# Third norm's squares on VectorE, two roots moved, router products by fours and a two-bit top-k

## The chip, the cores and the metric

One Trainium2 chip; the same program runs on its 8 cores, each on its own 4 of the 32 images' results. The metric is device time of the slowest core, in microseconds (us). TensorE does the matrix products and leaves them in PSUM; VectorE (DVE), ScalarE (ACT) and GpSimd (POOL) do the elementwise work; SyncE (SP) issues most transfers. Semaphores, set and awaited in the program, order the engines.

## The reference, cut to what matters

A two-layer vision tower on 32 images of 1025 tokens (a class token and 1024 patches) with 64 channels:

```python
h = patch_embedding(x) + pos;  h = concat([cls, h], axis=1)
h = h + gate(layernorm(h))                 # group norm of width 1: only its bias is left
w = layernorm(h) @ wr + br                 # router weight of each token
sel = top_k(w, 512 of 1025)[:511]          # per image
h = h + layernorm(h) + where(sel, (gelu(layernorm(h) @ w1 + b1) @ w2 + b2) * w, 0)
h = h + rnn(layernorm(h))                  # tanh recurrence over the 32 images
h = h + attention_and_experts(h)           # last layer, 4 images per core
```

A layer norm needs each token's mean square of the centred channels and the reciprocal root of it.

## The kernel before, in words

`front_phase` (L128) holds everything up to the recurrence and does it for all 32 images on each core, since the recurrence runs through the images; `back_phase` does attention and experts for 4 images a core and is not touched. An image is a tile of 128 x 2 x 257: 64 channels in each half of the partitions, four chunks of 257 tokens. Each engine has one list of instructions, written out by hand in the order in which they are to run.

**Norms.** There are three (n = 0, 1, 2). For each image the squares go into one of four shared buffers `sq` (`square` on ScalarE, L244; `square_early` on GpSimd, L250). `sums` (L268) adds them over the channels for four images at a time, into a PSUM tile that holds a group of 16 images; a new group of buffers is free when the sum is done. `take` (L277) copies a group's sums out, `root` (L282, L284) makes the reciprocal root by Ln and Exp, whose table must be loaded, `cut3` (L293 to L299, VectorE) splits it into three bf16 parts. `spread_it` (L315, L322) brings an image's roots to all its channels by a product into PSUM (a *spread*), and `scale` (L338; L335 for n = 2) multiplies the image by it.

**Stages.** (1) Embedding, with norm 0. (2) The gate: per image `gate`, a Silu on ScalarE, `gated_out` into one PSUM tile, and VectorE's `add_y` (L762) into the stream; squares of norm 1 on GpSimd, sums every fourth image, and the root of group 0 of norm 1 after image 26 (`ROOT_AT`, L653 to L655) with its cut on VectorE. (3) Before the MLP: 32 spreads and scalings of norm 1, with the router's products between them in pairs of images (`router_pair`, L499, by `PAIRS_AT`), the root row (`router_root`, L509) and the cut of group 1. GpSimd adds the normalised image to the stream (L728) for 20 images. (4) The MLP: per image four `widen` (L537), four Gelu (L675), four `narrow` (L553) and a last copy (L687), eight turns of TensorE. Between turns, by slot number, stand the totals of the top-k (`top_total`, L366). (5) The recurrence: tanh over the images, with norm 2.

**Top-k.** VectorE finds the 511th weight of each image bit by bit: count the tokens above a candidate (L826), have TensorE add the counts of the image's rows, keep the bit or not (L827), form the next candidate (L829, L832); 31 bits, 34 totals with the sign, the strict count and the ties, one every 3.5 turns. Then VectorE adds the remaining 12 images of the normalised stream (L854), the weights go out to DRAM and come back broadcast per image (L395, L403), and VectorE weighs each MLP output (`weigh`, L851) and adds it (`end`, L860).

**Third norm.** While the MLP is still running, from round 20 on, the four own images are centred (`centre_own`), squares are made by GpSimd (even images) and ScalarE (odd, by `SQUARE_AT`) and summed by `SUM_AT`. After the last copy (L687) come the table load (L689), the root of group 0, its cut, the first spread (L97 in the helper `mm2`), the last sum, and the second root, while the recurrence starts.

## Time and profile before

| | |
|---|---|
| two runs | 797.36 and 801.87 us, median 799.62 |
| profiled execution | 798.4 us; span of its slowest core 796.6 |
| spans of the 8 cores | 787.7 to 796.6 us |
| granted TensorE clock | 0.937 to 0.946 |
| busy: TensorE, VectorE, ScalarE, GpSimd | 689.4, 544.6, 397.5, 155.1 us |

The span is from the first to the last instruction of the slowest core; the execution's own time is 1.8 us longer. Times of day in the text are microseconds from the span's start. Busy shares are averages over stages with different limits. A granted clock of 1 is full speed.

### The profile page before, as it was taken

To read this page: it belongs to the slowest core of one execution; us is meant where nothing else is said; L and a number is where in the kernel's file an instruction comes from. 1 tells how busy PE (TensorE), PEld (TensorE's weight loads), DVE (VectorE), ACT (ScalarE), POOL (GpSimd) and SP (SyncE) were. 2 spreads that over 40 slices of the span, in tenths; PEclk is the share of its full clock that TensorE was granted. 3 is DMA by queue.
4 is the path that set the end of the run, shared out by engine and by line. 5 is a ranking of instruction groups with operands and counts; after the bars stand their busy time and mean duration, and the time that the engine had idled before them with its cause. 6 is when DMAs were issued, how large, how long until landed. Compare 5 with 4: busy or idle time off the path is not lost. (4 is left out here: it accounts for less than half of the span.)

```text
span 796.6 us, 20199 instructions; the slowest of 8 cores (787.7 to 796.6 us)
## 1 busy us (share of the span) xinstructions
PE 689.4 (87%) x8414; PEld 397.7 (50%) x8414; DVE 544.6 (68%) x1043; ACT 397.5 (50%) x671; POOL 155.1 (19%) x128
## 2 busy tenths in 40 slices
PE   5987986989999996995765899899989779899997
PEld 4653442657775662443543445444444355455553
DVE  1576756765577944653667688778854759988886
ACT  2444335148887985785531344454447553333332
POOL 0001552930001540004166111212113200000000
PEclk9998999989999997998886799999989899999999
DMA  7530000000006520005159040400000000000000
GB/s 202 140 103 1 2 2 2 1 2 3 3 16 187 161 75 1 2 2 143 59 98 131 2 63 1 61 2 1 2 1 1 2 1 3 16 2 16 2 15 15
DMA packets 18682, 30.69 MB, mean 39 GB/s; under 512 B 6078, under 2 KB 7872, under 8 KB 18464
## 3 DMA queue, kind: packets, MB, share of 16 engines
q1 hardware_dynamic: 18016, 28.35, 15.3%
q8 instruction: 67, 1.10, 0.6%
q10 hardware_dynamic: 576, 1.05, 0.4%
q14 instruction: 23, 0.19, 0.1%
HBM read 25.78 MB, written 3.55 MB: 37 GB/s over the span
## 5 line engine op out<-in xcount | busy, mean ns | idle before, releaser
L1658 DVE TENSOR_REDUCE mx<-pair 114x1 f32<-114x456 f32 (+3 forms) x188 | 108.2, 606 | 31.2 <-PE pair L1500 16.6
L1639 ACT ACTIVATE prob<-pair 128x684 f32<-128x684 f32 (+5 forms) x144 | 82.1, 597 | 81.6 <-PE pair L1549 58.7
L675 ACT ACTIVATE gelu_out<-front_ps,b 128x514 f32<-128x514 f32 x128 | 82.1, 689 | 43.8 <-issue 25.9
L1779 PE MATMUL pair<-HN,ex_w 64*64 64x257 f32 x1408 | 100.0, 398 | 2.1 <-DVE ex_hu L1896 1.6
L1865 ACT ACTIVATE sq<-pair 128x514 f32<-128x514 f32 x88 | 52.9, 601 | 96.1 <-PE pair L1779 96.1
L250 POOL TENSOR_TENSOR sq<-HC 128x514 f32<-128x514 f32 x42 | 52.8, 1278 | 209.4 <-ACT HC L350 162.4
L1497 PE MATMUL pair<-k_stack,q_stack 96*114 96x456 bf16 (+3 forms) x240 | 75.7, 352 | 14.1 <-DVE mx L1658 6.9
L537 PE MATMUL front_ps<-XN,w 64*64 64x257 f32 x1024 | 74.1, 392 | 0.5 <-DVE XN L338 0.5
L1896 DVE TENSOR_TENSOR ex_hu<-sq,pair 128x514 f32<-128x514 f32 x88 | 60.6, 688 | 15.1 <-PE pair L1779 10.0
L1779 PEld LDWEIGHTS pair<-HN,ex_w 64*64 64x64 f32 x1408 | 48.0, 136 | 44.4 <-DVE ex_hu L1896 30.5
L1546 PE MATMUL pair<-q_stack,k_stack 98*128 98x342 bf16 (+8 forms) x288 | 60.7, 283 | 7.8 <-ACT prob L1639 3.1
L1908 DVE TENSOR_TENSOR ex_hu<-ex_hu,pair 128x514 f32<-128x514 f32 x88 | 60.8, 691 | 6.3 <-PE pair L1779 3.6
L553 PE MATMUL front_ps<-gelu_out,w2c 64*64 64x257 f32 x896 | 61.4, 383 | 0.1
L1798 PE MATMUL pair<-ex_hu,ex_w 64*64 64x257 f32 x704 | 55.2, 383 | 5.6 <-DVE ex_out L1885 5.4
L1497 PEld LDWEIGHTS pair<-k_stack,q_stack 96*114 96x114 bf16 x240 | 32.4, 140 | 52.4 <-DVE mx L1658 38.2
L338 DVE TENSOR_TENSOR XN<-HC,front_ps 128x514 f32<-128x514 f32 x64 | 42.0, 686 | 19.5 <-PE front_ps L97 9.9
L537 PEld LDWEIGHTS front_ps<-XN,w 64*64 64x64 f32 x1024 | 42.1, 136 | 15.4 <-ACT gelu_out L675 3.2
L1563 PE MATMUL pair<-prob,v 128*32 128x342 f32 (+8 forms) x576 | 48.0, 406 | 0.0
L244 ACT ACTIVATE sq<-HC 128x514 f32<-128x514 f32 x54 | 31.4, 626 | 23.2 <-PE front_ps L268 22.5
L1757 POOL TENSOR_TENSOR lden<-two,lden 128x342 f32<-128x342 f32 x12 | 10.9, 912 | 157.4 <-DVE lden L1722 157.4
L553 PEld LDWEIGHTS front_ps<-gelu_out,w2c 64*64 64x64 f32 x896 | 33.6, 132 | 15.6 <-ACT XN L687 6.1
L1546 PEld LDWEIGHTS pair<-q_stack,k_stack 98*128 98x128 bf16 (+1 forms) x288 | 27.0, 103 | 27.2 <-ACT prob L1639 9.8
(229 smaller groups left out, 1240.3 us busy)
## 6 DMA issues: line engine op xcount, KB each, us to landing
gelu_out<-in_patches SPq DMA_DIRECT2D x16, 393.5 KB
silu_sel_hid<-sel_rows SPq DMA_DIRECT2D x32, 128.5 KB, 3.2
sel<-sel_rows SPq DMA_DIRECT2D x32, 128.5 KB, 3.4
q_stack<-parts_d SPq DMA_DIRECT2D x24, 128.5 KB, 4.5
parts_d<-part SPq DMA_DIRECT2D x12, 192.8 KB, 8.7
k_stack<-parts_d SPq DMA_DIRECT2D x24, 64.2 KB, 4.7
ex_w<-in_ex_w SPq DMA_DIRECT2D x2, 704.0 KB, 7.0
out<-ex_out ACTq DMA_DIRECT2D x4, 257.0 KB, 2.7
```

The lines of the kernel that those rows point to most:

```text
L537: last = nc.tensor.matmul(S[n % 2][rows(z), h, 0:CH], w1[rows(h), 128 * m + 64 * z:128 * m + 64 * z + 64], XN[rows(h), i, q, :], start=Tru ...
L553: last = nc.tensor.matmul(S[2][rows(h), q, 0:CH], (w2 if own(x) else w2c)[rows(z), m, :], gelu_out[rows(z), x % 2, m, q, h, :], start=turn ...
L675: nc.scalar.activation(gelu_out[:, i % 2, m, q, :, :], S[(4 * i + k) % 2][:, :, 0:CH], ACT.Gelu_apprx_tanh, bias=b1[:, m:m + 1]).then_inc( ...
L1497: last = nc.tensor.matmul(to, Q[g][0:HD * NT, h, TB * t:TB * t + TB], K[g][0:HD * NT, h // 2, s:s + w], start=True, stop=not edge)
L1546: last = nc.tensor.matmul(slot[0:m, z, 0:w], K[i % 3][:, kv, SB * s:SB * s + m], Q[i % 3][:, 2 * kv + z, t0:t0 + w], start=True, stop=not ...
L1639: nc.scalar.activation(prob[(u // 2) % 3][0:m, 2 * kv:2 * kv + 2, 0:w], ps[n % 2][0:m, :, 0:w], ACT.Exp, scale=0.25).then_inc(expd, 1)
L1658: nc.vector.tensor_reduce(out, places[(NU * x + n) % len(places)][0:TB, 0:nh * w].rearrange("p (h n) -> p h n", h=nh), axis=AX.X, op=ALU.m ...
L1779: last = nc.tensor.matmul(out[64 * c:64 * c + 64, h, 0:CH], w[64 * h:64 * h + k, 128 * t + 64 * c:128 * t + 64 * c + 64], x[64 * h:64 * h ...
L1798: last = nc.tensor.matmul(yp[64 * h:64 * h + 64, q, 0:CH], w2[64 * z:64 * z + 64, t, :], hu[2 * (tile % 3) + q][64 * z:64 * z + 64, h, :], ...
L1865: nc.scalar.activation(sl[n % 2][:], gp[:, :, 0:CH], ACT.Silu).then_inc(silu_done, 1)
L1896: nc.vector.tensor_tensor(buf[:], sl[n % 2][:], up[:, :, 0:CH], ALU.mult).then_inc(gated, 1)
L1908: nc.vector.tensor_tensor(buf[:], buf[:], wp[:, :, 0:CH], ALU.mult).then_inc(weighted, 1)
```

## The change

- **Third norm's squares** go into `XN`, the buffers of normalised images that the MLP has finished with, each image its own; 18 on VectorE, each following its image's `end`, and 14 on ScalarE (`SQUARE_AT`). GpSimd makes none. `SUM_AT` has its sums at rounds 21, 23, 24, 25, 27, 29, 31.
- **First root of norm 2** and its table load stand ahead of the MLP's last copy; its cut is in two halves around the last `weigh` and `end`.
- **Gate stage:** the root of group 0 stands behind image 20, its sums are issued in two halves on successive images, and the first ten spreads and scalings of norm 1 follow in the stage's last ten images.
- **Router** products by four images in four groups of columns, in another order with the 22 remaining spreads (`BETWEEN`), into another PSUM tile. GpSimd adds 16 images, VectorE 16.
- **Top-k** by two bits a step: three candidates, three counts, one total of three columns, a maximum; 19 totals, by `TOP_SLOT`. The ends of rows are masked by a tile `limit`, loaded, in place of memsets. The weights' rows lie so that four stores in place of eight take them out. Tiles `limit` and `codes` are loaded in the third batch of constants.

Cut to its core (indentation as in the file):

```diff
+++ after.py
...
 CENTRE_AT = 20
-SUM_AT = [21, 23, 24, 26, 28, 30, 31]
-SQUARE_AT = {21: (1, 3), 22: (5,), 23: (7,), 24: (9, 11), 25: (13,), 26: (15,), 27: (17,), 28: (19,), 29: (21,), 30: (23,),
-             31: (25, 27)}
-PAIRS_AT = {4: 2, 7: 2, 9: 4, 12: 2, 15: 2, 18: 2, 21: 2}
-ROW_ROOT_AT = 9
+SUM_AT = [21, 23, 24, 25, 27, 29, 31]
+SQUARE_AT = {CENTRE_AT: (None, 0, 1, 2), 21: (3,), 22: (7,), 23: (11,), 24: (15,), 26: (19,), 28: (23,), 30: (27,)}
+HALF = GROUP + 4
+EARLY_SCALES = B - HALF - 2
+BETWEEN = (("w", 2), ("s", 2), ("v", 1), ("w", 2), ("s", 4), ("w", 2), ("r", 1), ("s", 3), ("w", 1), ("s", 3), ("w", 1), ("s", 10))
 NSEL = 4
-NXP = 20
+NXP = 16
 BITS = 31
-NSTEP = BITS + 3
-TOP_END = 2 + 6 + 1 + 3 * BITS - 1 + 1 + 2 + 5 + 2 + 2
+PAIRS = BITS // 2
+NSTEP = 1 + 1 + PAIRS + 2
+TOP_SLOT = [TOP_AT + 3.5 * n if n < 2 else TOP_AT + 7 + 5.8 * (n - 2) if n < NSTEP - 2 else TOP_AT + 7 + 5.8 * PAIRS + 4 * (n - NSTEP + 2)
+            for n in range(NSTEP)]
+TOP_END = 3 + 5 + 1 + 3 * PAIRS + 8
 
...
+        def on_vector(r):
+            return BO <= r < B - TILES_ and r % TILES_ < TILES_ - 1
+
         def square(act, r, n):
+            if n == 2:
+                if own(r):
+                    act.wait_ge(copied[2], r + 1)
+                else:
+                    act.wait_ge(ended, r + 1)
+                nc.scalar.activation(XN[:, r, :, :], HC[:, r, :, :], ACT.Square).then_inc(squared_late[2], 1)
+                return
...
+        def sums(pe, k, n, halves=range(2)):
+
+            if 0 not in halves:
+                pass
+            elif n == 2:
+                pe.wait_ge(squared_late[2], sum(not on_vector(r) for r in range(TILES_ * k + TILES_)))
+                if k >= 1:
+                    pe.wait_ge(squared[2], sum(on_vector(r) for r in range(TILES_ * k + TILES_)))
             elif TILES_ * k < LATE[n]:
                 pe.wait_ge(squared[n], TILES_ * k + TILES_)
...
-            for q in range(2):
+            for q in halves:
                 for j in range(TILES_):
                     last = nc.tensor.matmul(S[3][32 * j:32 * j + 32, q, 0:CH], average[:, s, :],
-                                            sq[(TILES_ * k + j) % NSQ][:, q, :], start=s == 0, stop=s == GROUP // TILES_ - 1)
-            last.then_inc(summed[n], 1)
+                                            XN[:, TILES_ * k + j, q, :] if n == 2 else sq[(TILES_ * k + j) % NSQ][:, q, :], start=s == 0, stop=s == GROUP // TILES_ - 1)
+            if 1 in halves:
+                last.then_inc(summed[n], 1)
...
-            if n == 2 and m < LEAD:
+            if n == 2 and m < LEAD or n == 1 and m < EARLY_SCALES:
                 return S[2], 1
-            return S[(2, m % 3, 2 + m % 2)[n]], (1, 3, 2)[n]
+            if n == 1 and m < GROUP:
+                return S[m % 2], 2
+            if n == 1:
+                return S[(0, 1, 3)[(m - GROUP) % 3]], 2 if m < GROUP + 3 else 3
+            return S[(2, 0, 2 + m % 2)[n]], (1, 3, 2)[n]
...
                 pe.wait_ge(normed[n], m - deep + 1)
-            if n == 1 or m < B - LAG + AHEAD:
+            elif n == 1:
+                pe.wait_ge(normed[0], B)
+            if n == 1 and m == GROUP + 2:
+                pe.wait_ge(var_taken[1], 2)
+            if (EARLY_SCALES <= m if n == 1 else m < B - LAG + AHEAD):
...
                 sp.wait_ge(top, TOP_END)
-                to = sel_rows.rearrange("(i z) c n -> z c i n", z=2)
-                for z in range(2):
-                    for piece in range(4):
-                        p = 64 * z + 16 * (piece ^ 1)
-                        sp.dma_start(to[z, piece], wts[p:p + 16, :]).then_inc(sel_out, 16)
-                sp.wait_ge(sel_out, 16 * 8)
+                to = sel_rows.rearrange("(i j) c n -> j c i n", j=TILES_)
+                for j in range(TILES_):
+                    sp.dma_start(to[j], wts[32 * j:32 * j + 32, :]).then_inc(sel_out, 16)
+                sp.wait_ge(sel_out, 16 * TILES_)
                 halves = sel_rows.rearrange("i (h q) n -> i h q n", h=2)
                 sp.wait_ge(y_ready, B)
                 for i in range(B):
...
-                        sums(pe, (r - 7) // 4, 1)
+                        sums(pe, (r - 7) // 4, 1, [0])
+                    if r % 4 == 0 and r >= 8:
+                        sums(pe, (r - 8) // 4, 1, [1])
+                    if HALF + 2 <= r < B:
+                        spread_it(pe, r - HALF - 2, 1, r - HALF - 2)
...
+                def router_four(k):
 
                     for q in range(2):
-                        at = 31 - 16 * (1 - q) - j
-                        for z in range(2):
-                            last = nc.tensor.matmul(S[3][rows(z), 0, 0:CH], wr[:, at:at + 64], HC[:, 2 * j + z, q, :],
-                                                    start=j == 0 and q == 0, stop=j == B // 2 - 1 and q == 1)
-                    last.then_inc(w_pairs, 1)
+                        at = 15 - 8 * q - k
+                        for j in range(TILES_):
+                            last = nc.tensor.matmul(S[2][32 * j:32 * j + 32, 0, 0:CH], wr[:, at:at + 32], HC[:, TILES_ * k + j, q, :],
+                                                    start=k == 0 and q == 0, stop=k == B // TILES_ - 1 and q == 1)
+                    last.then_inc(w_fours, 1)
...
+                pe.wait_ge(in3, 16 * len(third))
+                pe.wait_ge(normed[1], EARLY_SCALES)
+                four, m = 0, EARLY_SCALES
+                for kind, count_ in BETWEEN:
+                    for _ in range(count_):
+                        if kind == "w":
+                            router_four(four)
+                            four += 1
+                        elif kind == "s":
+                            spread_it(pe, m, 1, m)
+                            m += 1
+                        elif kind == "v":
+                            sums(pe, B // TILES_ - 1, 1)
+                        else:
+                            router_root()
...
                     if n < 2:
-                        pe.wait_ge(normed[1], B - 1 + n)
+                        pe.wait_ge(normed[1], B)
...
                         pe.wait_ge(mlp_read, x)
+                    elif turn == 0:
+                        pe.wait_ge(top, 2)
...
-                        if step < NSTEP and 2 * (8 * i + at) >= 2 * TOP_AT + 7 * step:
+                        if step < NSTEP and 8 * i + at >= TOP_SLOT[step]:
                             top_total(pe, step)
                             step += 1
...
-                    if r == GROUP + 4:
+                    if r == HALF:
                         take(act, 0, 1)
-                    if r == ROOT_AT:
                         act.preload_act_table_set("natural_log_exp_and_others")
                         root(act, 0, 1)
                         act.preload_act_table_set("silu_and_others")
...
-                            if 1 <= k <= len(SQUARE_AT.get(i, ())):
-                                square(act, SQUARE_AT[i][k - 1], 2)
+                        if k < len(SQUARE_AT.get(i, ())) and SQUARE_AT[i][k] is not None:
+                            square(act, SQUARE_AT[i][k], 2)
+                    if i == B:
+                        act.preload_act_table_set("natural_log_exp_and_others")
+                        root(act, 0, 2)
...
-                act.preload_act_table_set("natural_log_exp_and_others")
-                root(act, 0, 2)
...
-                    pool.wait_ge(w_pairs, i // 2 + 1)
+                    pool.wait_ge(w_fours, i // TILES_ + 1)
                     nc.gpsimd.tensor_tensor(stream(i), stream(i), XN[:, i, :, :], op=ALU.add).then_inc(x_added, 1)
 
-                for r in range(0, LATE[2], 2):
-                    square_early(pool, r, 2)
...
-                    if i == ROOT_AT:
+                    if i == HALF + 1:
+                        dve.wait_ge(in3, 16 * len(third))
+                        nc.vector.tensor_copy(cst["ident16"], cst["ident"][:])
+                        nc.vector.tensor_tensor(bih[:], bih[:], bhh[:], ALU.add).then_inc(set_up, 1)
+                        dve.wait_ge(set_up, 2)
+                        nc.vector.tensor_scalar(keepb[:], keep[:], bih[:, 0:1], None, ALU.mult).then_inc(set_up, 1)
                         cut3(dve, 0, 1)
...
+                    if HALF + 2 <= i < B:
+                        scale(dve, i - HALF - 2, 1, i - HALF - 2)
+
+
+                for i in range(EARLY_SCALES, B):
+                    if i == GROUP:
+                        cut3(dve, 1, 1)
                     scale(dve, i, 1, i)
-                    if i == WLAG:
...
+                then(v.scalar_tensor_tensor(wts[:], wts[:], br[:, 0:1], limit[:], ALU.add, ALU.min))
+                one, all3 = total[:, 0:1], count[:, 0:1]
+                counting(0, v.tensor_scalar(mask, wts[:], 0.0, None, ALU.is_ge, ALU.add, accum_out=all3))
...
+                for n in range(PAIRS):
+                    now, after = state[n % 2], state[(n + 1) % 2]
+                    then(v.tensor_tensor(cand[:], codes[:, 3 * n:3 * n + 3], now[:, 0:1].broadcast_to([128, 3]), ALU.bitwise_or))
+                    for k in range(3):
+                        last = v.tensor_scalar((mask, eq, run)[k], u, cand[:, k:k + 1].bitcast(F32), None, ALU.is_ge, ALU.add,
+                                               accum_out=count[:, k:k + 1])
+                    counting(2 + n, last)
+                    then(v.scalar_tensor_tensor(now[:, 1:4].bitcast(F32), total, least[:, 0:1], cand[:].bitcast(F32), ALU.is_ge, ALU.mult))
+                    then(v.tensor_reduce(after[:, 0:1].bitcast(F32), now[:].bitcast(F32), axis=AX.X, op=ALU.max))
...
+                def square_ended(r):
+
+                    dve.wait_ge(ended, r + 1)
+                    nc.vector.tensor_tensor(XN[:, r, :, :], HC[:, r, :, :], HC[:, r, :, :], ALU.mult).then_inc(squared[2], 1)
+
+                for i in range(B - 1):
+                    weigh(i)
                     if i >= 1:
                         end(i - 1)
-                cut3(dve, 0, 2)
+                    if i >= 2 and on_vector(i - 2):
+                        square_ended(i - 2)
+                end(B - 2)
+                cut3(dve, 0, 2, [0, 1])
+                weigh(B - 1)
+                end(B - 1)
+                cut3(dve, 0, 2, [2, 3])
```

## Rows read from the trace of the kernel before

**Rows 1.** By stretch: per engine busy us (instructions), then TensorE's granted clock, DMA share, GB/s.
```profile
127.00:135.00 8.00, 6.57 (x80) 3.13 (x80) 3.15 (x5) 1.91 (x4) 2.08 (x2) 0.79 0.00 0
136.20:166.30 30.10, 27.62 (x216) 15.73 (x216) 24.85 (x39) 5.33 (x7) 25.91 (x20) 0.97 0.00 1
166.30:303.60 137.30, 135.25 (x2312) 90.65 (x2312) 90.01 (x254) 110.59 (x179) 23.77 (x15) 0.98 0.23 65
303.60:314.70 11.10, 5.02 (x30) 1.72 (x32) 5.66 (x9) 7.84 (x13) 0.00 (x0) 0.69 0.01 2
```

**Rows 2.** VectorE in order of time, gate stage: start us, us, operation, [idle before, releaser].
```profile
105.92 0.75 DVE L762 SCALAR_TENSOR_TENSOR HC<-front_ps,attn_bc,HC 128x514 f32<-128x514 f32 x1 [0.23 <-PE front_ps L439]
...
107.55 0.75 DVE L762 SCALAR_TENSOR_TENSOR HC<-front_ps,attn_bc,HC 128x514 f32<-128x514 f32 x1 [0.27 <-PE front_ps L439]
...
109.97 0.75 DVE L762 SCALAR_TENSOR_TENSOR HC<-front_ps,attn_bc,HC 128x514 f32<-128x514 f32 x1
...
120.12 0.75 DVE L762 SCALAR_TENSOR_TENSOR HC<-front_ps,attn_bc,HC 128x514 f32<-128x514 f32 x1 [0.87 <-PE front_ps L439]
122.62 0.43 DVE L293 CAST rstd_part<-rstd 128x514 bf16<-128x514 f32 x1 [1.74 <-ACT rstd L284]
...
126.39 0.74 DVE L762 SCALAR_TENSOR_TENSOR HC<-front_ps,attn_bc,HC 128x514 f32<-128x514 f32 x1
```

**Rows 3.** In order of time, before the MLP: three lines of TensorE, then three of VectorE.
```profile
133.68 1.08 PE L268 MATMUL front_ps<-sq,average 128*32 128x257 f32 x16
...
144.25 3.70 PE L499 MATMUL front_ps<-HC,wr 128*64 128x257 f32 x32
...
149.72 0.83 PE L97 MATMUL front_ps<-rstd_thirds,pick 128*128 128x257 bf16 x6
...
142.68 0.51 DVE L293 CAST rstd_part<-rstd 128x514 bf16<-128x514 f32 x1
...
147.89 1.88 DVE L338 TENSOR_TENSOR XN<-HC,front_ps 128x514 f32<-128x514 f32 x3
...
160.79 6.09 DVE L338 TENSOR_TENSOR XN<-HC,front_ps 128x514 f32<-128x514 f32 x10 [0.77 <-PE front_ps L97]
```

**Rows 4.** ScalarE in order of time, MLP stage: the last copy of images 0, 14, 18, 19, 30.
```profile
175.09 0.69 ACT L687 ACTIVATE XN<-front_ps,b 128x514 f32<-128x514 f32 x1 [0.18 <-PE front_ps L553]
...
228.91 0.69 ACT L687 ACTIVATE XN<-front_ps,b2c 128x514 f32<-128x514 f32 x1
...
243.48 0.69 ACT L687 ACTIVATE XN<-front_ps,b2c 128x514 f32<-128x514 f32 x1
...
252.76 0.69 ACT L687 ACTIVATE XN<-front_ps,b2c 128x514 f32<-128x514 f32 x1 [0.46 <-PE front_ps L553]
...
299.84 0.70 ACT L687 ACTIVATE XN<-front_ps,b2c 128x514 f32<-128x514 f32 x1
```

**Rows 5.** VectorE by line and shape: xcount, busy us, mean ns, idle before and its releaser.
```profile
L826 DVE TENSOR_SCALAR_CACHE_REDUCE rstd<-rstd,top_cand 128x257 f32<-128x257 f32 x31 | 14.9, 481 | 1.1
...
L827 DVE TENSOR_SCALAR top_kept<-front_ps,top_least,top_cand 128x1 f32<-128x1 f32 x31 | 8.6, 278 | 18.8 <-PE front_ps L366 18.8
...
L1670 DVE TENSOR_REDUCE mx<-mx 114x4 f32<-114x12 f32 x4 | 0.6, 155 | 0.0
```

**Rows 6.** VectorE in order of time, end of the top-k and first weighing.
```profile
229.12 0.43 DVE L844 TENSOR_TENSOR token_w<-rstd_rest,token_w 128x257 f32<-128x257 f32 x1
...
240.36 0.69 DVE L851 TENSOR_TENSOR XN<-XN,silu_sel_hid 128x514 f32<-128x514 f32 x1 [3.43 <-DMA silu_sel_hid<-sel_rows]
```

**Rows 7.** All engines in order of time, from the MLP's last copy to the recurrence.
```profile
302.94 0.69 ACT L687 ACTIVATE XN<-front_ps,b2c 128x514 f32<-128x514 f32 x1 [2.40 <-PE front_ps L553]
...
306.27 0.43 DVE L293 CAST rstd_part<-rstd 128x514 bf16<-128x514 f32 x1 [0.71 <-ACT rstd L284]
...
308.90 0.59 PE L97 MATMUL front_ps<-rstd_thirds,pick 128*128 128x257 bf16 x2 [6.03 <-DVE rstd_thirds L299]
...
309.42 1.94 PE L268 MATMUL front_ps<-sq,average 128*32 128x257 f32 x16
```

More of the change, by code:

```diff
@@ L364, in top_total @@
             pe.wait_ge(top_in, n + 1)
+            wide = 3 if 2 <= n < 2 + PAIRS else 1
             for k in range(2):
[L366 to L367 removed]
+                last = nc.tensor.matmul(total[rows(k), 0:wide], (before if n == NSTEP - 1 else same)[rows(k), rows(k)],
+                                        run[rows(k), CH - 1:CH] if n == NSTEP - 1 else count[rows(k), 0:wide], start=True, stop=True)
             last.then_inc(counted, 1)
@@ L840, in _ @@
-                then(v.tensor_copy(offs[:], total))
+                counting(3 + PAIRS, v.tensor_tensor_scan(run, eq, eq, 0.0, ALU.add, ALU.max))
+                then(v.tensor_copy(offs[:], one))
                 then(v.tensor_scalar(ge, run, offs[:, 0:1], need[:, 0:1], ALU.add, ALU.is_le))
```

104 lines of the change are left out of this document (32 added, 72 removed).

## The prediction

> **What bounds the kernel now.** I read the page first; its shares (the table above) name TensorE, but a share of the whole says little here, so the second view cuts the span where the code changes stage. The diff touches only the front phase, whose work ends near 361 us; everything after is kept, and I carry it over. The gate stage ends at 136.2, the rebuilding of normalised images before the MLP takes 30.1 us, the MLP 137.3, and the seam to the recurrence 11.1, at a clock of only 0.69 [rows 1]. In each I then looked for the wait that ends last.
>
> In the gate stage VectorE adds one image every 1.63 us; an interval that holds a sum of squares takes 2.42 (107.55 to 109.97). The root of group 0, made after image 26, opens a hole of 6.27 us between two adds (120.12 to 126.39), of which 3.77 pass from the start of the cut of that root to the add behind it [rows 2]. In the stage before the MLP TensorE is busy 27.6 of 30.1 us [rows 1], alternating spreads with router products, until the last ten images go at VectorE's 0.61 us each [rows 3]. In the MLP ScalarE's last copy of an image shows the pace: 14 images in 53.82 us (3.84 each) beside the top-k, then 4 in 14.57 (3.64 each), then 11 in 47.08 (4.28 each) with sums and squares [rows 4]. At the seam the last copy starts at 302.94, the first cut at 306.27, and TensorE gets its first spread at 308.90 [rows 7].
>
> **The change part by part**, against the profiled execution: 798.4 us, span 796.6 and 1.8 around it; the median of the two runs shown is 1.2 higher.
>
> *Gate stage.* Each sum is split over two images. A whole one takes TensorE 1.08 us [rows 3] and lengthens its interval by 0.79 [rows 2], so 0.29 is covered; a half (0.54) then shows 0.25, two of them 0.50. Four sums stand beside spreads before image 20: 4 x 0.29 = **-1.2**. After image 22 ten spreads and scalings join. VectorE then has an add and a scaling in each interval, as it already has up to image 20, where the interval is the same 1.63; TensorE too. I cost them at nothing; uncovered they are ten times 0.61 us of VectorE, which no row supports. The root moves from image 26 to 20. It still needs both table loads, now with the 0.6 us copy of the sums directly ahead, but one more image passes before the hole, and the cut runs as GpSimd's four squares end rather than in their midst: 2.6 us as at the seam (306.27 to 308.90) instead of 3.77. I take the hole 1.0 shorter (bounds 0 and 2.3). Queued behind the cut's wait are the next add and scaling, and GpSimd's next squares behind that add. The three small set-up operations of VectorE, moved ahead of the cut, pass while it waits for the root. After the hole the clock is down, 0.79 over 8 us [rows 1]; the images there now carry spreads and half sums: +1.0 (bounds 0 and 2). The last half sum comes later, about 1.4 us, delaying ScalarE's last four squares and the second root; that is consumed in the next stage. Gate: **-1.2** (-3.5 to +1).
>
> *Before the MLP.* 16 router pairs become 8 fours. Four pairs take 3.70 us (0.93 each), and eight products that are spread over four column groups, as a four is, take 1.08 with their end: the sum [rows 3]. I take 1.0 a four: TensorE saves some 7 us here, and ten spreads (three take 0.83) are gone. But VectorE has its own list. It waits for two fours and a spread (2.4), scales two images (1.2), waits for the sum and two more fours (2.2), scales four (2.4), cuts group 1, scales sixteen (0.4 wait, then 9.8). The cut takes 5.2 us (142.68 to 147.89) under GpSimd's adds, which run here after the change too (twenty took 25.9 us, so sixteen from the first four on end near 22 us) [rows 1, 3]. The second root, about 5.8 us after the stage's start by ScalarE's four squares, table load, copy and two passes, is ready before that cut. Sum 23.6; with gaps 24.2 against 30.1: **-5.9**. Counting TensorE alone would give 30.1 - 7 - 2.8 = 20.3, -9.8, and that is the far end; the near one is -1, where VectorE's two early waits double. The Trainium skill, TensorEngine Tiling (Array Packing), section PSUM Bottleneck, warns that faster tiled products can leave the copies out of PSUM as the limit; by that rule the stage is priced by VectorE, -5.9 and not -9.8. No run yet shows a four.
>
> *Top-k.* 34 steps become 19. The 34 cost (3.84 - 3.64) x 16 images = 3.3 us. A two-bit step on VectorE is, from rows: wait for the total 0.38, keep 0.28, the small maximum 0.16, the or of the codes about as much, three counts at 0.48, some gaps: 2.5 [rows 5]. The slots lie 5.8 turns apart; a turn is 3.64/8 = 0.455, so 2.64 on average, but three of the fifteen gaps are 5 turns (2.27), each stalling TensorE by 0.25; with some 0.08 a step for the issue, 2.3. **-1.0** (-2 to +1, the lower end being the 19/34 share with no stall). The four mask memsets become part of the next operation, a saving VectorE alone sees. The last total is at slot 106 instead of 124: 18 x 0.48 = 9 us earlier. GpSimd now adds 16 images, VectorE the other 16 (four more, 2.4 us), and 4 instead of 8 row stores go ahead of the selection loads on SP. Before, 11.2 us lay between the top-k's last step at 229.12 and the first weighing at 240.36, which waited for those loads [rows 6]; VectorE's adds (9.8) now end about as they land. So the weighings start some 10 us earlier within the MLP.
>
> *Third norm's squares.* GpSimd's 14 go; VectorE takes 18, ScalarE 14 instead of 18. An image costs VectorE two operations at 0.61, and 1.66 with its share of squares. The top-k ended 63.2 us into the MLP (229.5 - 166.3); 10 earlier, and 9.8 of adds behind it, the weighings start near 64, their first two paced by the loads to 66. So image 12 is ended at 84 and image 16 at 91, while ScalarE asks for them in rounds 23 and 24, about 95.5 and 99.5 (252.76 plus two and three rounds of 4.28, less 166.3, and one activation) [rows 4, 6]. VectorE meets the MLP's front near image 25. So nothing waits, and squares into spent image buffers no longer wait for the four shared ones. ScalarE's rounds with two squares and a sum become single: I take 1.3 off the 4.28 pace's excess of 7.0 [rows 4], less 0.4 for three squares in round 20, whose copies alternate with TensorE: **-0.9** (-3 to +2).
>
> *Seam.* Table load and root (2.6: from the last copy's end, 303.63, to the first cut, 306.27) now pass in the 2.4 us in which ScalarE waited for the last image; its copy moves by 0.2. The cut starts at about 303.1, gives way to the last weighing and end after two of four steps, and closes at 306.9, so the spread comes at 306.95 instead of 308.90; the last square is done before it [rows 7]. All that follows hangs on that spread: **-1.9** (-4 if the clock falls less, -1). What is late next is the second root.
>
> *Two more loads* on SP, about 0.5 us each between patch loads in the first stage: later patches wait for buffers anyway; 0, at most +1.
>
> Sum: -1.2 - 5.9 - 1.0 - 0.9 - 1.9 = **-10.9**; 798.4 - 10.9 = 787.5, and 0.6 for the median being higher: **788**.
>
> **The rivals.** *The clock falls before the MLP.* TensorE will be busy some 17 of 24 us there; after waits of 2 us each in the hole of the gate stage it fell to 0.79. At the lower level everything ahead of the cut doubles: VectorE's waits of 4.6 count twice, and spreads with fours between them become dearer than the scalings they feed, another 1: +5.6, **793.5**. Against it: the second stage's last 6 us ran spreads alone, at 0.97 overall. The Trainium skill, TensorE: Matmul & The Clock Gate, says under Why this matters for your kernels that gaps in TensorE's work bring the half clock back; by that rule the time is 793.5, and the row of the gate's hole agrees.
>
> *The two-bit step is too long (the slower side).* TensorE's order is fixed, so each total it has to wait for stops the MLP. The three counts, the maximum and the or hang on each other. The gain is used up from 2.64 + 10.9/15 = 3.37 us a step; at 3.7 it is 15 x 1.06 = 16 more: **804**. Every piece of the step but the maximum's exact form has a row near, so this is weak.
>
> *VectorE falls behind in the MLP.* If the weighings start no earlier, squares for sums that now stand a round earlier (27 for 28, 29 for 30) are late by up to one round, with ScalarE and so the activations behind the wait: +5, **793**. For it: 18 squares more on VectorE; against: 11 us of slack at image 12.
>
> *More than counted.* If the clock holds over the shorter seam (its sum took 1.94, against 1.08 in the gate stage) [rows 3, 7] and after the gate's hole, another 5: **782.5**.
>
> *It doesn't do what it says:* the root ahead of the last copy only pushes that copy by as much; then 790, inside the range.
>
> **How the numbers follow.** Forecast (784 to 792) 0.56, clock 0.15, late VectorE 0.08, more than counted 0.17, long steps 0.04. Two per cent, about what a measurement of this kernel can tell from no change, is 16 us: below 783.6 lies the fourth rival, above 815.6 almost nothing; I leave 0.03 there, for long steps at their worst. The range leaves out the long steps and the ends of the second and fourth cases: 781 to 795.
>
> **What would show it.** Before the MLP: about 24 us from last add to first widening, VectorE waiting twice ahead of its cut. Top-k: keep-to-keep at or below 2.64. Weighings from about 64 us after the first widening. Seam: 4 us from last copy to spread. Clock near 1 in all but hole and seam. Wrong if the stage before the MLP stays over 28 us, or rounds of the MLP exceed 5 us.

## Result: 791.2 us, a gain of 1%; two of the six terms missed, each by over 2 us

The changed kernel takes 791.18 us (median of 14 runs, 785.49 to 797.99); the kernel before, beside it, 797.36 (13 runs). The ratio is 0.9895, 95% interval 0.9871 to 0.9919: 8.4 us less (6.2 by the medians), where 10.9 were worked out. The forecast of 788 lay 3.2 us under the measured median, which is inside the stated range of 781 to 795. The change is real, since the interval leaves out 1, but under 2%.

The page after: spans of the eight cores from 778.3 to 786.9 us (profiled run 788.73), then busy time by engine, and TensorE's busy tenths and clock in 40 slices.

```profile
span 786.9 us, 20064 instructions; the slowest of 8 cores (778.3 to 786.9 us)
PE 688.0 (87%) x8374; PEld 391.5 (50%) x8374; DVE 547.4 (70%) x1044; ACT 396.5 (50%) x667; POOL 126.7 (16%) x110
...
PE   6887979789999997995766999999989779899997
...
PEclk9998999989999998998875999999986799999999
```

The shares tell little, as before. The windows by stretch do: stretches as in [rows 1], the columns too; the last runs from the last copy's start to the recurrence's first product.

```profile
136.20:163.30 27.10, 19.68 (x204) 9.31 (x198) 20.03 (x28) 6.63 (x9) 21.10 (x16) 0.93 0.00 1
163.30:300.80 137.50, 135.17 (x2252) 88.56 (x2252) 93.81 (x255) 111.37 (x178) 0.00 (x0) 0.98 0.21 65
300.80:307.20 6.40, 2.35 (x18) 0.74 (x18) 4.36 (x7) 2.86 (x6) 0.00 (x0) 0.65 0.00 0
```

Before the MLP TensorE's busy time fell from 27.6 to 19.7 us, at a lower clock than before (0.93, was 0.97). The stage shrank by half as much: this window starts with the last add, which [rows 1]'s 30.1 leaves out, and counted from the start of the last add both times it went from 30.9 to 27.1. The MLP did not shrink.

The time of a run is that of the slowest of eight cores, and the work behind the last h product, which no edit touches, scatters by up to 11 us between cores. So every kernel has two more measures: the median over its eight cores of each stage's length (first add to last add; to the first widening; to the last copy's start; to the first recurrence product; to the last h product), from its one profile, and the mean of the eight cores' spans, averaged over the runs (standard error 0.2 to 0.9 us). Runs in which one half of the chip was disturbed are left out; they were two of e1's four and two of e5's, and for e1 no ratio is on record. "Sum" adds the five stages.

| kernel | gate | before MLP | MLP | seam | recurrence | sum | mean span | ratio to before |
|---|---|---|---|---|---|---|---|---|
| before | 64.2 | 30.9 | 136.45 | 8.4 | 46.55 | 286.5 | 790.4 | 1 |
| changed | 62.9 | 27.1 | 137.25 | 6.5 | 46.4 | 280.2 | 783.0 | 0.9895 |
| e1 squares second | 62.95 | 27.1 | 134.9 | 6.3 | 46.1 | 277.4 | 781.0 | none |
| e2 fours under cut | 63.0 | 24.9 | 136.8 | 6.05 | 46.35 | 277.1 | 779.6 | 0.9873 |
| e3 adds behind cut | 62.7 | 22.8 | 138.1 | 5.8 | 46.5 | 275.9 | 780.5 | 0.9874 |
| e4 root behind copy | 63.05 | 27.15 | 137.25 | 8.4 | 47.85 | 283.7 | 786.7 | 0.9938 |
| e5 one-bit steps | 63.05 | 27.1 | 138.1 | 6.35 | 46.2 | 280.8 | 782.1 | 0.9892 |
| e6 squares on GpSimd | 62.75 | 27.1 | 135.55 | 6.5 | 46.85 | 278.8 | 782.7 | 0.9927 |
| e7 whole sums | 64.2 | 27.5 | 136.6 | 6.05 | 46.3 | 280.7 | 783.9 | 0.9922 |
| e8 e1 + e2 + e3 | 63.0 | 23.8 | 134.9 | 6.45 | 46.05 | 274.2 | 779.6 | 0.9886 |
| e9 e1 + adds behind keys | 63.1 | 22.8 | 136.25 | 6.45 | 46.0 | 274.6 | 779.2 | 0.9887 |
| e10 e1 + e2 | 62.7 | 24.9 | 134.2 | 6.45 | 47.7 | 276.0 | 778.6 | 0.9875 |
| e11 changed, again | 62.95 | 27.15 | 137.3 | 6.5 | 46.4 | 280.3 | 783.2 | 0.9923 |

By stage the change brought: gate -1.3, before the MLP -3.8, MLP +0.8, seam -1.9; -6.3 in all, and -7.4 by the mean span. e11, the same kernel profiled once more, agrees with its first profile within 0.1 us in every stage, so a stage's median tells what the ratio of the slowest core can't (0.9895 and 0.9923 for one kernel). Against the kernel before in its own comparison e11's mean span is 6.8 us shorter.

What the five stages leave out does not explain itself. The first stage, which got the two more loads, averages 70.7 us over the cores in both profiles, but single cores of the 13 profiles lie between 68 and 78, so the sixth term of the sum (0, at most +1) is not resolved. The work behind the last h product averages 434.8 us over the cores in the one profile of the kernel before and 430.2 to 432.1 in the twelve others; why is open.

A stage's median can also move in a kernel whose edit lies elsewhere. The MLP's first piece, from the first widening to the first copy, takes 8.3 us before, 8.9 in the changed kernel, 8.4 in e2, 8.2 in e7 and 8.3 in e10. TensorE starts the MLP at its lower level (granted clock 0.50 from 163.34 to 169.12 in the changed kernel's profile). Products at half speed go on for 2.5 to 5.5 us before, 5.0 to 5.8 in the changed kernel. A difference of 0.7 us in an MLP median is therefore no effect of an edit until the copies show it: copies 0 to 14 and 14 to 30 take 52.9 and 72.2 us on all eight cores of the changed kernel, of e2 and of e7.

**The gate stage's hole,** VectorE and TensorE in order of time (start us, us, engine, operation, [idle before, releaser]):

```profile
111.82 0.75 DVE L795 SCALAR_TENSOR_TENSOR HC<-front_ps,attn_bc,HC 128x514 f32<-128x514 f32 x1 [0.87 <-PE front_ps L465]
...
115.89 1.13 PE L457 MATMUL front_ps<-XN,wg 64*64 64x257 f32 x8 [4.13 <-ACT silu_sel_hid L682]
...
117.94 0.75 DVE L795 SCALAR_TENSOR_TENSOR HC<-front_ps,attn_bc,HC 128x514 f32<-128x514 f32 x1 [0.75 <-PE front_ps L465]
```

6.12 us from add to add, with TensorE idle for 4.13, where [rows 2] has 6.27. What ends the hole is another wait than before. There the add followed the cut at once; here the cut is done at 117.18 and the add waits 0.75 more for TensorE, which waited for the Silu behind ScalarE's second table load and then ran its products at half speed (eight in 1.13 us, where the full clock takes 0.66).

**Before the MLP,** the same view.

```profile
144.36 1.95 PE L529 MATMUL front_ps<-HC,wr 128*32 128x257 f32 x32
145.07 0.97 DVE L311 CAST rstd_part<-rstd 128x514 bf16<-128x514 f32 x1
...
149.17 1.64 DVE L317 SCALAR_TENSOR_TENSOR rstd_thirds<-rstd_part,less,rstd_rest 128x514 bf16<-128x514 bf16 x1
150.87 0.62 PE L97 MATMUL front_ps<-rstd_thirds,pick 128*128 128x257 bf16 x4 [2.63 <-DVE rstd_thirds L317]
151.30 1.91 DVE L364 TENSOR_TENSOR XN<-HC,front_ps 128x514 f32<-128x514 f32 x3 [0.49 <-PE front_ps L97]
152.41 1.84 PE L529 MATMUL front_ps<-HC,wr 128*32 128x257 f32 x16
154.83 1.89 DVE L364 TENSOR_TENSOR XN<-HC,front_ps 128x514 f32<-128x514 f32 x3 [1.62 <-PE front_ps L97]
157.19 6.09 DVE L364 TENSOR_TENSOR XN<-HC,front_ps 128x514 f32<-128x514 f32 x10 [0.48 <-PE front_ps L97]
```

Two fours, 32 products, take 1.95 us: a four is 0.97, as taken. From the end of the last add (136.94) to the cut pass 8.1 us (worked out: 8.2), the cut takes 5.75 (5.2), and from its end at 150.81 to 163.28, when the sixteenth image is scaled, 12.5 (10.2). In that last part the four at 152.41 takes 1.84 in place of 0.97, and VectorE waits 1.62 us for the three images behind it. TensorE had waited 2.63 us for the cut. The fall came 1.5 us after it had work again, as the granted clock (the column behind the five engines) shows:

```profile
150.87:152.10 1.23, 0.62 (x5) 0.34 (x6) 0.80 (x2) 0.00 (x0) 1.23 (x2) 1.00 0.00 0
152.40:154.20 1.80, 1.80 (x18) 0.62 (x18) 0.81 (x2) 0.00 (x0) 1.80 (x2) 0.55 0.00 0
```

**The MLP.** Copies 0 to 14 take 52.92 us (53.82 in [rows 4]); the copies of images 19 to 30 start at 248.75 and 297.56, 48.81 us apart where it was 47.08. One round with a sum and a square:

```profile
273.11 0.69 ACT L709 ACTIVATE gelu_out<-front_ps,b 128x514 f32<-128x514 f32 x1 [0.91 <-PE front_ps L570]
...
273.70 0.62 ACT L255 ACTIVATE XN<-HC 128x514 f32<-128x514 f32 x1
...
274.22 0.68 ACT L709 ACTIVATE gelu_out<-front_ps,b 128x514 f32<-128x514 f32 x1
274.79 0.59 ACT L295 ACTIVATE rstd<-front_ps 128x514 f32<-128x514 f32 x1
274.95 0.66 PE L570 MATMUL front_ps<-XN,w 64*64 64x257 f32 x8 [0.17 <-ACT gelu_out L709]
```

ScalarE's square stands between the first and the second Gelu of an image; TensorE's next widening waits for the second. The kernel before has its squares behind the second at the earliest.

**The seam.**

```profile
298.27 1.28 ACT L718 ACT_TABLE_LOAD   x1
299.56 0.63 ACT L300 ACTIVATE rstd<-rstd 128x514 f32<-128x514 f32 x1
300.23 0.63 ACT L302 ACTIVATE rstd<-rstd 128x514 f32<-128x514 f32 x1
300.78 0.69 ACT L724 ACTIVATE XN<-front_ps,b2c 128x514 f32<-128x514 f32 x1
300.89 0.43 DVE L311 CAST rstd_part<-rstd 128x514 bf16<-128x514 f32 x1 [0.71 <-ACT rstd L302]
...
304.85 0.59 PE L97 MATMUL front_ps<-rstd_thirds,pick 128*128 128x257 bf16 x2 [4.14 <-DVE rstd_thirds L317]
```

Table load and root fill the wait of [rows 7], and the spread follows the last copy's start by 4.07 us where it was 5.96.

### The profile page after: what moved, and what is told of

Read it like the earlier page. It is cut to its first block and busy times, and to the rows that moved or that the text cites. A ratio compares the mean times of both kernels' runs of the same rounds, so it can differ in the third digit from the quotient of the medians.

```text
span 786.9 us, 20064 instructions; the slowest of 8 cores (778.3 to 786.9 us)
## 1 busy us (share of the span) xinstructions
PE 688.0 (87%) x8374; PEld 391.5 (50%) x8374; DVE 547.4 (70%) x1044; ACT 396.5 (50%) x667; POOL 126.7 (16%) x110
## 5 line engine op out<-in xcount | busy, mean ns | idle before, releaser
L264 POOL TENSOR_TENSOR sq<-HC 128x514 f32<-128x514 f32 x28 | 28.6, 1048 | 105.3 <-ACT HC L376 81.1
L1408 POOL MEMSET k_stack<- 2x2056 bf16 x3 | 5.4, 1806 | 201.3 <-POOLq L70 201.2
L617 PE MATMUL front_ps<-XN,w_ih 64*64 64x257 f32 x256 | 36.0, 401 | 1.0 <-DVE XN L361 1.0
## 6 DMA issues: line engine op xcount, KB each, us to landing
k_stack<-parts_d SPq DMA_DIRECT2D x24, 64.2 KB, 4.9
```

## The experiments

Every edit is made in the changed kernel; line numbers move by one or two.

**e1: the squares behind the second activation.**

```diff
-SQUARE_AT = {CENTRE_AT: (None, 0, 1, 2), 21: (3,), 22: (7,), ... 30: (27,)}
+SQUARE_AT = {CENTRE_AT: (None, 0, 1, 2), 21: (None, 3), 22: (None, 7), ... 30: (None, 27)}
```

> The changed kernel with ScalarE's squares of rounds 21 to 30 behind the second activation of the round and not behind the first; nothing else is moved. Theory (the square stands between two activations that TensorE feeds back to back, and pushes the next two turns): rounds that hold a square and follow a sum fall from 5.04 to about 4.4 us, the round with a square alone from 4.02 to 3.64, the MLP from 137.3 to about 134, the whole to about 0.985 of the kernel before. Rival (the MLP's second half is long because ScalarE is simply full, or because the sums now read other buffers): the place of the square does not matter, the rounds stay at 5.04 and the whole at 0.989.

MLP 134.9, 2.35 less than the changed kernel and 1.55 less than before; 134 had been expected. Its mean span, from two runs, is 2.0 less. A round with sum and square:

```profile
271.47 1.10 PE L571 MATMUL front_ps<-XN,w 64*64 64x257 f32 x16
272.20 1.27 ACT L710 ACTIVATE gelu_out<-front_ps,b 128x514 f32<-128x514 f32 x2 [0.91 <-PE front_ps L571]
272.39 1.04 PE L589 MATMUL front_ps<-gelu_out,w2c 64*64 64x257 f32 x16
...
273.84 0.64 ACT L256 ACTIVATE XN<-HC 128x514 f32<-128x514 f32 x1
```

The two Gelus are together again, and TensorE goes from widening to narrowing without a wait. Of the five rounds with sum and square that took 5.04 us, four fell to 4.64, what a round with a sum alone takes, and one to 4.90 (about 4.4 had been expected); rounds with a square alone fell from 4.02 to the bare 3.64. Behind the second Gelu a square is free. The square's place, not its number or engine, cost the 2.35 us.

**e6: the third norm's squares as in the kernel before**, GpSimd's fourteen, ScalarE's eighteen, shared buffers, and the old rounds of the sums:

```diff
+                for r in range(0, LATE[2], 2):
+                    square_early(pool, r, 2)
...
-SUM_AT = [21, 23, 24, 25, 27, 29, 31]
+SUM_AT = [21, 23, 24, 26, 28, 30, 31]
```

> The changed kernel with the third norm's squares back in the four shared buffers, even images on GpSimd, odd ones on ScalarE behind the second activation, sums at the old rounds: the title's part alone undone. Theory (the squares on VectorE in themselves give the MLP nothing; they only lost 2.4 us by standing behind the first activation): the MLP goes from 137.3 to about 135.5, better than the changed kernel's, the whole to about 0.987. Rival (moving them off GpSimd does relieve the rounds): the MLP goes to 137.5 or more, the whole to 0.99 or above.

MLP 135.55, 1.7 less than with the change, all of it between copies 14 and 30 (70.5 us, was 72.2, on every core), and 0.9 less than before, as much as copies 0 to 14 gained by the top-k. So the change that its title names first lost 1.7 us; placed as in e1 it gains 0.65 (135.55 to 134.9; 70.5 to 69.7 between copies 14 and 30). In the kernel before, a sum on three cores also waits up to 1.7 us for GpSimd's squares, so that copies 14 to 30 take 70.5 us on the quickest cores and 72.2 on the slowest; in e6, where GpSimd squares the same images, all cores take 70.5. The ratio, 0.9927, shows none of this, and the mean span only 0.3 of it: this kernel's recurrence came out 0.45 longer.

**e2: four fours, not two, under the second root's cut.**

```diff
-BETWEEN = (... ("s", 4), ("w", 2), ("r", 1), ("s", 3), ("w", 1), ("s", 3), ("w", 1), ("s", 10))
+BETWEEN = (... ("s", 4), ("w", 4), ("r", 1), ("s", 16))
```

> The changed kernel with the two fours that stand between the late spreads moved ahead of the root row, so that TensorE has work under the cut of group 1. Theory (TensorE stands for 2.6 us under the cut, comes back at the lower clock, and a four of 1.84 us between the spreads keeps VectorE waiting 1.6 and 0.5): the stage before the MLP falls from 27.1 to about 25 us, no gap over 0.5 us between the sixteen last scalings, the whole to about 0.9865. Rival (the miss of 2 us in this stage is GpSimd's contention with the cut, not the clock): the stage stays at 27 and the whole at 0.989.

24.9 us, 2.2 less: the missing piece of the prediction's largest term.

```profile
146.37 1.64 DVE L317 SCALAR_TENSOR_TENSOR rstd_thirds<-rstd_part,less,rstd_rest 128x514 bf16<-128x514 bf16 x1
148.06 0.62 PE L97 MATMUL front_ps<-rstd_thirds,pick 128*128 128x257 bf16 x4 [0.91 <-DVE rstd_thirds L317]
148.50 9.70 DVE L364 TENSOR_TENSOR XN<-HC,front_ps 128x514 f32<-128x514 f32 x16 [0.49 <-PE front_ps L97]
```

TensorE waits 0.91 instead of 2.63 and VectorE scales its sixteen images in one run of 9.70. The same work, moved under a wait, is worth 2.2 us, by the clock and by the spreads no longer standing behind fours together; e3 tells the two apart.

**e3: GpSimd's sixteen adds wait for the cut.**

```diff
+                    if i == 0:
+                        pool.wait_ge(split[1], 8)
                     pool.wait_ge(normed[1], i + 1)
```

> The changed kernel with GpSimd's sixteen adds begun only when the cut of group 1 is done. Theory (GpSimd's adds hold the cut's four operations up, 5.8 us for what takes 2.4 alone): the cut takes 2.4, the stage before the MLP falls from 27.1 to about 23.5, and since the gap of TensorE under the cut goes too, perhaps 22.5; the adds end 11 us into the MLP, ahead of the copies that need them, the whole goes to about 0.985. Rival (the cut is slow for another reason, or the adds then slow the top-k's first steps and delay the copies): the stage stays above 26, or the MLP grows by what the stage gives.

22.8 us, 4.3 less; the MLP 0.85 longer. Order of TensorE's work as in the changed kernel:

```profile
141.19 0.42 DVE L311 CAST rstd_part<-rstd 128x514 bf16<-128x514 f32 x1
142.91 0.75 DVE L317 SCALAR_TENSOR_TENSOR rstd_thirds<-rstd_part,less,rstd_rest 128x514 bf16<-128x514 bf16 x1
143.74 4.99 POOL L765 TENSOR_TENSOR R<-R,XN 128x514 f32<-128x514 f32 x4 [13.36 <-DVE rstd_thirds L317]
...
145.72 1.08 PE L529 MATMUL front_ps<-HC,wr 128*32 128x257 f32 x16
...
147.17 7.89 DVE L364 TENSOR_TENSOR XN<-HC,front_ps 128x514 f32<-128x514 f32 x13 [0.64 <-PE front_ps L97]
```

The cut takes 2.47 us (141.19 to 143.66) in place of 5.75 beside the adds, and TensorE's wait under it is gone. So the same two fours, still between the same spreads, run at the full clock, 1.08 each, and VectorE waits 0.64 us for the images behind them, where the changed kernel has 1.62 and 0.48. Of these 2.1 us about 1.5 are the clock's and 0.6 the place's; all eight cores show it. The adds now reach into the top-k's start, where operations that read two operands from SBUF are held up: there one takes 1.24 us, normally 0.48, and one of three columns 1.04, normally 0.16.

**e8: e1, e2 and e3 together.**

> The changed kernel with three edits together: squares behind the second activation, both late fours under the cut, GpSimd's adds behind the cut. If they add: gate 62.9, before the MLP 22.8 less what remains of the gap (22 to 22.8), MLP 134.9 with the 0.9 that the late adds cost (135.8), seam 5.8; that is 6 to 7 us under the changed kernel, 0.981 to 0.982 of the kernel before. Rival (the fours under the cut give nothing once the cut is short, and delay the spread after it): before the MLP 23.5 or more, the whole 0.984.

MLP 134.9 in the median as in e1, but 23.8 us before it, 1.0 more than e3 alone: the rival. With four fours under a cut of only 2.5 us the spread stands behind the fours, and VectorE waits 2.69 us for it. And on two of the eight cores (the others 0.72 to 0.76) an early operation of the top-k, on the weights, was held up by GpSimd and took 6.9 us:

```profile
151.41 9.70 DVE L365 TENSOR_TENSOR XN<-HC,front_ps 128x514 f32<-128x514 f32 x16 [2.69 <-PE front_ps L97]
153.73 14.81 POOL L766 TENSOR_TENSOR HC<-HC,XN 128x514 f32<-128x514 f32 x12
161.94 6.88 DVE L844 SCALAR_TENSOR_TENSOR token_w<-token_w,br,limit 128x257 f32<-128x257 f32 x1
```

It ends 0.28 us after GpSimd's last add (168.54), and the MLP of these two cores takes 139.5 us, which the median hides and the time of the slowest core does not. The front is 6.0 us shorter than the changed kernel's by the stages, the mean span 3.4; the ratio expected, 0.981 to 0.982, was missed (0.9886).

**e9: e1, and the adds behind the top-k's keys.**

```diff
+                    if i == 0:
+                        pool.wait_ge(top, 7)
                     pool.wait_ge(normed[1], i + 1)
```

> The squares behind the second activation (as in the run that moved them alone), and GpSimd's sixteen additions of the gate's output held until VectorE has made the top-k's keys, so that they meet neither the cut of the second root nor the first operations of the top-k that read two operands. My theory: the stage from the last addition to the first widening is 22.8 us, as where the additions waited for the cut alone (27.1 in the changed kernel); the MLP 134.9 or a little less, since the operation on the weights that took 6.9 us beside the additions takes 0.5; the last h product comes 6.5 us earlier than in the changed kernel (at 344.2); the ratio to the kernel before is 0.981 if the untouched rest is as long as in the other runs. Rival: the additions, which now start some 10 us later, hold up the last copies of the first images, which wait for them: the MLP is then over 137 us and the gain is under 4.5 us.

22.8 us before the MLP, as expected, but 136.25 for the MLP in the median and 148.5, 143.0 and 140.2 on three cores. My own reason was wrong in one place: the two-bit step has an operation with two operands in SBUF too, of three columns. On the core with 148.5:

```profile
168.59 14.81 POOL L766 TENSOR_TENSOR HC<-HC,XN 128x514 f32<-128x514 f32 x12
171.12 12.31 DVE L857 TENSOR_TENSOR top_cand<-top_codes,top_state 128x3 int32<-128x3 int32 x1
184.80 0.27 PE L395 MATMUL front_ps<-top_count,same_image 64*64 64x3 f32 x2 [11.37 <-DVE rstd L859]
```

An operation of 0.16 us took 12.31, until GpSimd was through, and TensorE, whose order has the total next, stood for 11.37. On the other two its longest was 6.19 and 2.78 us. The stated rival (late adds hold up the last copies) is not what happened.

**e10: e1 and e2 only.**

> The squares behind the second activation and two more router fours under the second root's cut, both as in the runs that made them one by one. If the two gains add up: before the MLP 24.9 us (27.1), MLP 134.9 (137.25), the last h product at 346.2 (350.7), ratio to the kernel before 0.984. Rival: the earlier MLP start gives the top-k's first step less cover and the MLP keeps 1 us more.

24.9 and 134.2 us: both gains (the 0.7 under e1's MLP lie in the piece up to the first copy), and the operation that took 6.9 us in e8 takes 0.49 on every core. The recurrence is 47.7; over the cores it takes 45.7 to 45.8 on three and 47.6 to 47.9 on five. The mean span is the lowest of all, 778.6, but its lead over e9, e8 and e2 (0.6 to 1.0) is little more than the errors of the means. It is 11.4 us below before and 4.6 below the changed kernel in the same comparison (783.2); ratio 0.9875 (0.9844 to 0.9905) against e11's 0.9923 (0.9893 to 0.9952), whose intervals just overlap; 0.984 had been expected. It is the version I would keep.

**e11: the changed kernel again.**

> The changed kernel itself beside the two, on the same chip: the stages as in its own profile (62.9, 27.1, 137.25, 6.5, 46.4) within 0.4 us each, ratio 0.9895. What the stages of this second profile differ by is what one profile can tell; the rest behind the last h product, which no edit touches, may differ by up to 3 us.

As expected in every stage; the ratio 0.9923 instead of 0.9895.

**e4: the root behind the last copy**, its cut in one piece behind the last weighing and end:

```diff
-                    if i == B:
-                        act.preload_act_table_set("natural_log_exp_and_others")
-                        root(act, 0, 2)
...
-                cut3(dve, 0, 2, [0, 1])
                 weigh(B - 1)
                 end(B - 1)
-                cut3(dve, 0, 2, [2, 3])
+                cut3(dve, 0, 2)
```

> The changed kernel with the first root of the third norm and its table load put back behind the MLP's last copy, and the cut in one piece behind the last weighing and end: this part alone undone. Theory: the seam from last copy to the first product of the recurrence goes back from 6.5 to about 8.4 us, the whole from 0.9895 to about 0.992. Rival (the clock at the seam decides, or the recurrence absorbs an earlier start): the seam grows and the recurrence shrinks by as much, the whole stays.

Seam 8.4, the kernel before's to the tenth. The recurrence became 1.45 longer as well, and the mean span 3.7, near the sum of both. In the changed kernel all eight cores take 46.3 to 46.5 there, in e4 seven take 47.8 to 47.9; in the kernel before, with the same seam of 8.4, three take 47.7 to 47.9 and five 45.9 to 46.5. So the 1.9 us are the root's. The 1.45 are the clock's: in the recurrence's first 6.2 us the granted clock reads 0.50 in e4 (core 7) and 0.81 in the changed kernel (core 7), and the second group of eight x products takes 1.98 us there, 1.09 here. It is so in all 13 profiles: the cores with 47.6 us or more are those whose products run at half speed for 4.6 to 6.7 us, on all others it is 1.4 or less. The seam's length alone doesn't decide which it is (in e6, with a seam of 6.5, four cores of each kind). What does is open.

**e5: thirty-one one-bit steps** in place of the two-bit ones, 34 totals as before, all else as in the change (`NSTEP = BITS + 3`, slots 3.5 turns apart).

> The changed kernel with the top-k back to one bit a step: 34 totals, one every 3.5 turns; masks, layout and the four row stores stay new. Theory (each step costs TensorE some 0.1 us, and the earlier end of the top-k is worth only the slack that VectorE then has): images 0 to 14 take 53.8 and not 52.9 us, the first weighing moves from 64 to about 73 us into the MLP, and with squares on VectorE and sums that stand a round earlier some sums come late: the MLP goes from 137.3 to 139 or more, the whole to about 0.992. Rival (the top-k is hidden either way): only the 0.9 us return, the MLP is 138, the whole 0.9905.

MLP 0.85 longer, copies 0 to 14 in 53.83 us (before: 53.82); first weighing 73.1 us after the first widening instead of 64.05, and the late rounds as they were. That is the rival's figure (138; the theory had 139 or more). The nine microseconds by which the top-k ends earlier were used by nothing; only the cost of its totals to TensorE counts.

**e7: the gate's sums whole.**

```diff
-                        sums(pe, (r - 7) // 4, 1, [0])
-                    if r % 4 == 0 and r >= 8:
-                        sums(pe, (r - 8) // 4, 1, [1])
+                        sums(pe, (r - 7) // 4, 1)
```

> The changed kernel with each sum of the gate stage issued whole, as before. Theory: the gate stage, first add to last, goes from 62.9 back by 1.2 to about 64.1 us, the next stage gets about 0.7 of it back since the last squares and second root come sooner; the whole 0.990. Rival (the half sums cost as much as the whole ones, and the stage's gain is the root's place alone): the stage stays at 62.9 or falls.

Gate 64.2, 1.3 longer: the halves are its whole gain. The next stage did not give 0.7 back in the median (27.5, +0.4), which lies between two groups: 26.7 us on four cores, 28.3 on the other four. On the first the later of the two fours behind the cut takes 1.08 us, on the second both take 1.94. So the clock decided it, by how long it stayed at its lower level.

## Point by point

- **Gate, -1.2:** -1.3 measured. By e7 the halves alone bring 1.3. The hole hardly shrank (6.12 and 6.27 us), since ScalarE's table loads and the lower clock, not VectorE's cut, end it now; the root's move, priced at -1.0, and the images behind it, priced at +1.0, together changed next to nothing. The sum is right by luck: of its inner terms only the -1.2 of the halves is confirmed, and two of about 1 us each cancelled. The set-up operations did not pass while VectorE waited for the root either: the root was ready at 113.83, they kept VectorE until 114.72; it cost nothing.
- **Before the MLP, -5.9:** -3.8. The waits ahead of the cut (2.37 and 2.01, forecast 2.4 and 2.2) and the four were right, and the cut cost 0.5 more than its 5.2. The step that failed is "scales sixteen (0.4 wait, then 9.8)": it measured 12.5, because the two fours left behind the cut held up the spreads, most of it at the lower clock. No term of the sum stands for a wait of TensorE under the cut. The fall of the clock was stated as a rival, but ahead of the cut; it came behind, after TensorE's 2.63 us of waiting. Fours and clock together cost 2.2 by e2, of which some 1.5 are the clock's by e3. The Trainium skill's rule (TensorE: Matmul & The Clock Gate, Why this matters for your kernels: gaps in TensorE's work bring the half clock back) points to this, and the four of 1.84 behind the wait, against 1.08 in e3 without one, agrees. The other rule used, the Trainium skill's in TensorEngine Tiling (Array Packing), PSUM Bottleneck, that the copies out of PSUM can be left as the limit, agrees too: TensorE's busy time fell by 7.9 us and the stage by 3.8, and in e2 the stage ends in one run of scalings, 9.7 us long.
- **Top-k, -1.0:** -0.9 (copies 0 to 14), confirmed by e5. Keep to keep took 2.73 us on average (2.32 to 2.90), over the 2.64 named as the sign, because a turn took 0.47 us here (3.76 a round) and not 0.455: the slots set it, not VectorE, whose own step is shorter (it fits into 2.32). The weighings start 64.1 us after the first widening, forecast 64.
- **Third norm's squares, -0.9:** +1.7. The step that failed is "I take 1.3 off the 4.28 pace's excess": I counted operations per round and not their place. The diff shows the squares moved from behind the second Gelu (k = 1) to behind the first (k = 0), and I did not price that; e1 returns 2.35. The size of +1.7 stands by e6; the difference to the kernel before alone is less sure, as its eight cores take from 135.5 to 137.3. The prediction's sign of being wrong, rounds over 5 us, was met (5.04, five times), though the kernel before already has two of 5.02. Nothing waited on VectorE's squares, as stated.
- **Seam, -1.9:** -1.9, by the waits named; e4 undoes exactly that.
- **The clock** was to be near 1 in all but hole and seam. It was not: 0.55 behind the cut, and 0.50 in the MLP's first 5.8 us.
- **The slower side** did not come: the two-bit step stayed under its limit of 3.37 us. e9 shows what a step that is too long does: TensorE stood for 11.37 us on one core.

With -1.3, -3.8, -0.9, +1.7 and -1.9 the sum is -6.2, beside -6.3 by stages and -7.4 by mean spans. That the forecast still lay within 3.2 us of the median owes something to luck: the slowest core's time fell by 8.4 us by the ratio, 2 more than the stages account for.

## What to carry to other kernels

Where an in-order engine feeds another, price the place of an added instruction as well as its time: the same ScalarE square cost 0.4 us between two activations that TensorE waits for, and nothing behind them. When a stage is filled with work that has no dependence, lay it under the waits, not between them, but no more of it than the wait is long (e8). And count the wait of TensorE itself: what followed 2.63 us of it was paid at the lower clock. And where the untouched part of a kernel scatters more than the gain sought, compare the lengths of stages over all cores.

## What the runs showed of the hardware

- **VectorE and GpSimd in SBUF.** A VectorE operation with two operands in SBUF beside a row of GpSimd adds may pass in 0.72 us or be held until the row ends: 6.88 us (e8, two cores of eight), 12.31 us for three columns (e9). In e3 all eight cores lost 0.9 us between copies 0 and 14, in e9 2.3 us or more. VectorE's scalings, with one operand in PSUM, kept 0.61 us an image beside the same adds. The Trainium skill, SBUF — State Buffer, Who interferes with whom, calls the shared ports an exclusive lock and not a division of bandwidth; the 12.31 us agree, and the hold lasted for ten of GpSimd's adds in a row (1.23 us each), not for one. The cut, 5.75 us beside the adds and 2.47 without, fits it too. So slow a case came on three cores of eight in e9 and on two in e8; which ones is open.
- **The clock behind a wait.** A wait of 2.63 us was followed first by 1.2 us at a granted clock of 1.00, then by products at half speed (a four 1.84 us, at 152.41); one of 0.91 in e2 by spreads at their usual 0.38. How long half speed lasts differs between cores of one kernel: both fours at 1.94 or one in e7, 1.4 us or less against up to 6.7 us at the start of the recurrence.
- **The recurrence** takes 45.6 to 48.0 us on different cores of the same kernel (e6); nearly all of the difference arises in its first 7 us, where the products run at half speed or not.
